# Expert outputs weighted before they are stored, and added in DRAM, instead of gathered and mixed at the end

### Which function is being tuned?

```python
def _L0_ffn_ref(hidden_states, gate_w, experts_w1, experts_w2, shared_gate_up, shared_down):
    ...
    router_logits = x @ gate_w.T
    probs = jax.nn.softmax(router_logits, axis=-1)
    topk_w, topk_idx = jax.lax.top_k(probs, K)            # K = 6, E = 64
    topk_w = topk_w / jnp.sum(topk_w, axis=-1, keepdims=True)
    combine = jnp.sum(jax.nn.one_hot(topk_idx, E, dtype=x.dtype) * topk_w[..., None], axis=1)
    h = jax.nn.silu(jnp.einsum('th,eih->tei', x, experts_w1))   # 176 hidden
    y = jnp.einsum('tei,ehi->teh', h, experts_w2)
    routed_out = jnp.einsum('teh,te->th', y, combine)
    gu = x @ shared_gate_up.T
    g, u = jnp.split(gu, 2, axis=-1)
    shared_out = jax.nn.silu(g) * u @ shared_down.T
    return (routed_out + shared_out).reshape(orig_shape)

x = x + jnp.tanh(g_xattn[0]) * attention(_layernorm(x), ctx, ...)
x = x + jnp.tanh(g_ffn[0]) * _L0_ffn_ref(_layernorm(x), ...)
```

### What does the change do?

- The row of a token in `slots` now carries its six logits less the largest one, and its own number instead of six row numbers.
- For each pair VectorE picks the logit of the tile's expert, and ScalarE takes its exponential (`weigh`) and scales the output with it when it copies it to `y_sb`.
- `routed` is gone. Two arrays of 1,152 rows (`sums`) take its place: the first tile of a pair is added into `sums[0]` and the second into `sums[1]`, by indirect DMAs with `compute_op=ALU.add`. Rows without a token go to 128 spare rows behind the 1,024, so all 128 rows of each tile are written.
- A scatter waits until the scatter of the pair before into the same array has landed.
- The two arrays are zeroed by two DMAs from ScalarE's queue at steps 88 and 89 of the attention stage.
- At the end both arrays are loaded in two halves; VectorE adds the two halves, and scales by the common factor (`e6s`) while it adds to the residual. All eight shared-expert blocks are added by VectorE. The output is stored in two halves.

```diff
@@ -39,7 +39,9 @@
     FAR = 8192
     CAP = NT
     RR = 4
-    RW = T + 2 * K
+    RW = T + 2 * K + 1
+    SINK = NT
+    ACC = NT + P
 
     es = ExitStack()
     with es:
@@ -54,7 +56,7 @@
         k_parts = nc.dram_tensor("k_parts", [B, 3, P, T], F32).ap()
         mask_rows = nc.dram_tensor("mask_rows", [B, 8, T], F32).ap()
         slots = nc.dram_tensor("slots", [E * CAP + P, RW], F32).ap()
-        routed = nc.dram_tensor("routed", [NT * K, T], F32).ap()
+        sums = [nc.dram_tensor(f"sums{n}", [ACC, T], F32).ap() for n in range(2)]
 
 
         x_sb = sb("x_sb", [P, B, T])
...
@@ -98,14 +101,14 @@
         slot_u = sb("slot_u", [P, B, 8], U32)
         g_idx = sb("g_idx", [P, OVER + 1], U32)
         t_sel = sb("t_sel", [P, 2, 8])
-        t_min = sb("t_min", [P, 2])
+        t_min = sb("t_min", [P, RR, 2])
+        e_w = sb("e_w", [P, RR, 2])
         tri = sb("tri", [P, P], F16)
         tri_f = sb("tri_f", [E, E])
         ones16 = sb("ones16", [P, P], F16)
         ones_f = sb("ones_f", [E, 1])
         e6 = sb("e6", [P, B, K])
         e6s = sb("e6s", [P, B])
-        ww = sb("ww", [P, B, K])
         n_e = sb("n_e", [E, 1])
         c128 = sb("c128", [E, 7])
         c_tmp = sb("c_tmp", [E, 7])
@@ -139,7 +142,7 @@
             probs = attention.enter_context(nc.sbuf_tensor("probs", [P, 4, 2 * TC * T], F32))
             o_sb = attention.enter_context(nc.sbuf_tensor("o_sb", [P, 2, 4, T], F32))
         with ExitStack() as late:
-            y6 = late.enter_context(nc.sbuf_tensor("y6", [P, B, K, T], F32))
+            y2 = late.enter_context(nc.sbuf_tensor("y2", [P, 2, B, T], F32))
         w_sb2 = sb("w_sb2", [P, WR, WP])
         s_h = sb("s_h", [P, SC, NT])
         s_th = sb("s_th", [P, 2, 512])
...
@@ -339,19 +344,14 @@
             number, half = {0: (1, 0), 2: (1, 1), 4: (2, 0), 6: (2, 1), 7: (4, 0), 1: (7, 0), 3: (6, 0), 5: (0, 0)}[b]
             return bank[number][:, half * T:half * T + T]
 
-        DOWN_ON_DVE = {0: 2, 2: 2, 4: 4, 6: 4, 7: 5}
+        DOWNS = {0: 2, 2: 2, 4: 4, 6: 4, 7: 5, 1: 6, 3: 7, 5: 8}
+        DOWNS_SOON = 6
 
         def expert_of(e, i, over):
             return over[i] if e.over() else e.tile(i)
 
         def first(e, n):
             return e.v < n
-
-        ON_PE = (1, 3, 5)
-
-        def mixed_by(b):
-            side = b in ON_PE
-            return mixed[side], sum((b2 in ON_PE) == side for b2 in range(b + 1))
 
         def ranks(eng, link, b):
             eng.wait_ge(top_done, b + 1)
@@ -520,13 +520,14 @@
                 sp.nop()
 
             sp.wait_ge(scattered, 1)
-            for b in range(B):
-                src = routed[b * P * K:(b + 1) * P * K, :].rearrange("(p k) t -> p k t", k=K)
-                sp.dma_start(y6[:, b, :, :], src).then_inc(y6_in[b], 16)
-            for b in range(B):
-                sp.wait_ge(*mixed_by(b))
-                sp.dma_start(out[:, b, :], x_sb[:, b, :]).then_inc(stored, 16)
-            sp.wait_ge(stored, 16 * B)
+            for h in range(2):
+                for n in range(2):
+                    src = sums[n][0:NT, :].rearrange("(p b) t -> p b t", b=B)
+                    sp.dma_start(y2[:, n, 4 * h:4 * h + 4, :], src[:, 4 * h:4 * h + 4, :]).then_inc(y2_in[h], 16)
+            for h in range(2):
+                sp.wait_ge(mixed, 4 * h + 4)
+                sp.dma_start(out[:, 4 * h:4 * h + 4, :], x_sb[:, 4 * h:4 * h + 4, :]).then_inc(stored, 16)
+            sp.wait_ge(stored, 16 * 2)
 
 
         @block.gpsimd
@@ -574,15 +575,17 @@
             link(pool.memset(v_pad[:, :, :, :, D:D + 1], 1.0))
             pool.iota(iota_e[:], pattern=[[1, E]], base=0, channel_multiplier=0, allow_small_or_imprecise_dtypes=True).then_inc(consts, 1)
             pool.iota(iota_c[:], pattern=[[P, B + 1]], base=0, channel_multiplier=1, allow_small_or_imprecise_dtypes=True).then_inc(consts, 1)
-            pool.iota(xn[:, :, T + K:RW], pattern=[[K * P, B], [1, K]], base=-FAR, channel_multiplier=K, allow_small_or_imprecise_dtypes=True).then_inc(consts, 1)
+            pool.iota(xn[:, :, T + 2 * K], pattern=[[1, B]], base=0, channel_multiplier=B, allow_small_or_imprecise_dtypes=True).then_inc(consts, 1)
             pool.iota(iota_p[:], pattern=[[0, 1]], base=0, channel_multiplier=1, allow_small_or_imprecise_dtypes=True).then_inc(consts, 1)
+            pool.iota(sink[:, 0:1], pattern=[[0, 1]], base=SINK, channel_multiplier=1, allow_small_or_imprecise_dtypes=True).then_inc(consts, 1)
+            pool.iota(sink[:, 1:2], pattern=[[0, 1]], base=-SINK, channel_multiplier=-1, allow_small_or_imprecise_dtypes=True).then_inc(consts, 1)
             pool.memset(t_sel[:], 0.0).then_inc(consts, 1)
             pool.memset(g_off[:, B, :], float(FAR * B))
             pool.iota(g_off[:, 0:B, :], pattern=[[P, B], [CAP, E]], base=0, channel_multiplier=1, allow_small_or_imprecise_dtypes=True).then_inc(consts, 1)
             pool.iota(c128[:], pattern=[[P, 7]], base=P, channel_multiplier=0, allow_small_or_imprecise_dtypes=True).then_inc(consts, 1)
             pool.iota(iota_q[:], pattern=[[1, NOV]], base=0, channel_multiplier=0, allow_small_or_imprecise_dtypes=True).then_inc(consts, 1)
             pool.memset(prod[:], 0.0).then_inc(z_row_done, 1)
-            pool.wait_ge(consts, 9)
+            pool.wait_ge(consts, 11)
             pool.sem_inc(consts, 1)
 
             pool.memset(q_st[2][:, :, :].bitcast(F32), 0.0).then_inc(zeroed[2], 1)
@@ -643,12 +646,16 @@
                 for i in range(2):
                     pool.wait_ge(idx, e.tile(i) + 1)
                     pool.wait_ge(y_done, e.tile(i) + 1)
+                    if first(e, 1):
+                        pool.wait_ge(sums_zeroed, 32)
+                    else:
+                        pool.wait_ge(y_out[y_ring(Pair(e.v - 1), i)], 16 * (Pair(e.v - 1).use(2) + 1))
                     pool.sem_inc(pool_steps, 1)
                     at = (2 * e.r + i) % 8
                     pool.indirect_dma_start(
-                        out=routed, out_offset=bass.IndirectOffsetOnAxis(ap=s_idx[:, at:at + 1], axis=0),
-                        in_=y_sb[:, y_ring(e, i), :], in_offset=None, bounds_check=NT * K - 1,
-                        oob_is_err=False).then_inc(y_out[y_ring(e, i)], 16)
+                        out=sums[i], out_offset=bass.IndirectOffsetOnAxis(ap=s_idx[:, at:at + 1], axis=0),
+                        in_=y_sb[:, y_ring(e, i), :], in_offset=None, bounds_check=ACC - 1,
+                        oob_is_err=True, compute_op=ALU.add).then_inc(y_out[y_ring(e, i)], 16)
 
             def patch(i, done):
                 pool.sem_inc(pool_steps, 1)
@@ -678,9 +685,9 @@
                     pool.wait_ge(v_y, i + 1)
                     pool.sem_inc(pool_steps, 1)
                     pool.indirect_dma_start(
-                        out=routed, out_offset=bass.IndirectOffsetOnAxis(ap=s_idx[:, 0:1], axis=0),
-                        in_=y_sb[:, 0, :], in_offset=None, bounds_check=NT * K - 1,
-                        oob_is_err=False).then_inc(v_out, 16)
+                        out=sums[0], out_offset=bass.IndirectOffsetOnAxis(ap=s_idx[:, 0:1], axis=0),
+                        in_=y_sb[:, 0, :], in_offset=None, bounds_check=ACC - 1,
+                        oob_is_err=True, compute_op=ALU.add).then_inc(v_out, 16)
                     pool.wait_ge(v_out, 16 * i + 16)
                     pool.sem_inc(v_free, 1)
             with pool.Else():
@@ -739,7 +746,10 @@
 
             heads = slots[0:E * CAP, :].rearrange("(e p) w -> p e w", p=CAP)[0:P]
             act.wait_ge(z_row_done, 1)
+            none = q_lane(0, 0, 1).rearrange("p (o w) -> p o w", o=1).to_broadcast([16, 9, HP * T])
             for a in range(STEPS + 2):
+                if a in SUMS_ZEROED_AT:
+                    act.dma_start(sums[a - SUMS_ZEROED_AT[0]].rearrange("(p n r) t -> p n (r t)", p=16, n=9), none).then_inc(sums_zeroed, 16)
                 if a in blanks_at:
                     n = 4 * blanks_at[a]
                     act.dma_start(heads[:, n:n + 4, :],
@@ -777,8 +787,8 @@
                         act.wait_ge(pv_done, (p - 4) // 2 + 1)
                     act.activation(probs[:, p % 4, 0:1024], score[p % 2][:, :], ACT.Exp, scale=1.0 / ROOT).then_inc(exp_done, 1)
             shared_tanh(0)
-            act.wait_ge(soft, 1)
-            act.activation(e6[:, :, :], e6[:, :, :], ACT.Exp).then_inc(softd, 1)
+            act.wait_ge(soft, B)
+            act.activation(e6[:, :, :], xn[:, :, T + K:T + 2 * K], ACT.Exp).then_inc(softd, 1)
 
 
             def take_x(e):
@@ -795,19 +805,20 @@
                 act.activation(th[:, e.r % 2, :], bank[3 + e.r % 2][:, 0:3 * P], ACT.Tanh, scale=0.5).then_inc(th_done, 1)
 
             def take_y(e):
+                act.wait_ge(e_done, e.v + 1)
                 for i in range(2):
                     act.wait_ge(s2, e.tile(i) + 1)
                     if not first(e, 2):
                         act.wait_ge(y_out[y_ring(e, i)], 16 * e.use(2))
```

(104 more changed lines are left out.)

### What does the profiler show before the change?

The page is one execution under the profiler, slowest core; times in us unless marked ns, Lnnn a source line. Parts: engine busy times, 40 slices in busy tenths (PEclk is TensorE's granted clock), DMA queues, the critical chain, the costliest instruction groups (busy, mean ns, idle before and its releaser), DMA issues.

```text
span 387.4 us, 6789 instructions
## 1 busy us (share of the span) xinstructions
PE 325.8 (84%) x2211; PEld 234.0 (60%) x2211; DVE 237.7 (61%) x690; ACT 163.5 (42%) x283; POOL 190.0 (49%) x242
## 2 busy tenths in 40 slices
PE   3058799497699999888686979999999999999954
PEld 1036466355375656554333448888888888888843
DVE  5748978376578787764347756545454645453376
ACT  5001177263355665566401124444444445453062
POOL 7865203025176868687455623455545454545200
PEclk9759999799889999999969999999999999999989
DMA  4899988556450529959661247999999644421595
GB/s 153 250 277 283 287 285 274 174 170 181 133 169 28 182 82 327 405 234 329 237 230 63 107 141 203 314 316 323 321 326 306 216 102 138 120 66 48 172 420 181
DMA packets 41715, 83.04 MB, mean 214 GB/s; under 512 B 6519, under 2 KB 31104, under 8 KB 40648
## 3 DMA queue, kind: packets, MB, share of 16 engines
q1 hardware_dynamic: 24720, 55.99, 44.6%
q10 hardware_dynamic: 11392, 13.46, 11.1%
q0 software_dynamic: 5568, 13.16, 9.0%
HBM read 54.03 MB, written 30.65 MB: 219 GB/s over the span
## 4 chain that ended last, share of the span: by engine, by line
PE 59%; DMA 16%; DVE 11%; SPq 5%; issue 3%; POOL 3%; ACT 1%; ACTq 1%; POOLq 0%; DVEq 0%
PE score L1330 8%; PE b L1202 5%; PE score L1220 5%; PE score L1334 5%; PE score L1170 5%; PE b L1236 5%; PE score L1348 4%; PE b L1348 4%; PE b L1318 4%; PE score L1349 4%; PE b L1349 4%; DVE mx L966 3%; DMA y<-routed 3%; DMA q_st<-nm 3%; DMA q_st<-q_parts 3%
## 5 line engine op out<-in xcount | busy, mean ns | idle before, releaser
L966 DVE TENSOR_REDUCE mx<-b 128x2 f32<-128x512 f32 x128 | 82.8, 683 | 33.2 <-PE b L1202 33.1
L648 POOL DMA_INDIRECT routed<-y_sb,s_idx x66 | 64.2, 973 | 66.0 <-DVE s_idx L1054 32.7
L778 ACT ACTIVATE probs<-score 128x1024 f32<-128x1024 f32 x64 | 65.2, 1023 | 56.6 <-PE score L1220 56.4
L1202 PE MATMUL b<-k_st,q_st 126*128 126x256 f32 x256 | 61.2, 342 | 23.3 <-DMA q_st<-q_parts 18.0
L1202 PEld LDWEIGHTS b<-k_st,q_st 126*128 126x128 f32 x256 | 42.5, 204 | 47.2 <-DMA q_st<-q_parts 18.8
L612 POOL DMA_INDIRECT slots<-xn,slot_u x48 | 47.8, 996 | 24.1 <-issue 18.0
L1220 PE MATMUL score<-q_st,k_st 128*128 128x512 f32 x128 | 42.9, 420 | 2.4 <-DMA q_st<-nm 2.4
L1075 DVE SCALAR_TENSOR_TENSOR hs<-th,score 128x256 f32<-128x256 f32 x33 | 13.9, 422 | 48.2 <-ACT th L795 45.5
L1236 PE MATMUL b<-probs,v_pad 128*32 128x256 f32 x512 | 35.4, 395 | 0.9 <-ACT o_sb L772 0.9
L1330 PE MATMUL score<-xe,w_sb 128*128 128x128 f32 x264 | 34.9, 275 | 0.3 <-ACT xe L788 0.3
L1330 PEld LDWEIGHTS score<-xe,w_sb 128*128 128x128 f32 x264 | 32.1, 192 | 0.6 <-issue 0.6
(11 more groups left out here) (177 smaller groups left out, 541.0 us busy)
## 6 DMA issues: line engine op xcount, KB each, us to landing
w_sb<-in_w_pair SPq DMA_DIRECT2D x32, 736.0 KB, 6.3
slots<-prod ACTq DMA_DIRECT2D x16, 536.0 KB, 5.7
rows<-slots SPq DMA_DIRECT2D x32, 268.0 KB, 5.0
y<-routed SPq DMA_DIRECT2D x8, 768.0 KB, 8.9
k_st<-k_parts SPq DMA_DIRECT2D x32, 128.0 KB
q_st<-q_parts SPq DMA_DIRECT2D x24, 128.0 KB
k_parts<-high SPq DMA_DIRECT2D x8, 256.0 KB, 3.4
routed<-y_sb,s_idx POOLq DMA_INDIRECT x66
```

The lines of the kernel that those rows point to most:

```text
L648: pool.indirect_dma_start(out=routed, out_offset=bass.IndirectOffsetOnAxis(ap=s_idx[:, at:at + 1], axis=0), in_=y_sb[:, y_ring(e, i), :], ...
L778: act.activation(probs[:, p % 4, 0:1024], score[p % 2][:, :], ACT.Exp, scale=1.0 / ROOT).then_inc(exp_done, 1)
L966: dve.tensor_reduce(mx[:, b % 2, :, h % 2 * HP + h // 2], bank[a_bank[a]].rearrange("p (c s) -> p c s", c=TC), AX.X, ALU.max).then_inc(max ...
L1202: last = mm(bank[a_bank[a]][:, c * T:(c + 1) * T], q_st[b % 3][0:AROWS, h % 2 * HP + h // 2, c * P:(c + 1) * P], k_st[b % 3][0:AROWS, h // ...
```

### How fast was the old version?

| | us |
|---|---|
| median of 3 runs | 389.78 |
| lowest and highest | 387.05 and 392.43 |
| the profiled execution | 389.31 |
| its span in the trace | 387.4 |

### What happened to the run time?

The edit cost 17.1% of the run time.

The changed kernel takes 456.14 us (median of 4 runs, 454.71 to 457.74) against 389.17 us for the kernel before on the same chip: a ratio of 1.1713, 95% interval 1.1615 to 1.1812. It is slower by 67 us.

The account below looks back on a forecast made before the run. TensorE set the expert stage's pace at 3.84 us a pair; after the change one scatter landing would be the floor while weights load. 390 - 10 + 24 + 2 = 406, put at 402 us, range 380 to 420.

Parts of the forecast that it names:

- the serial wait: Expert stage while weights load: one scatter landing becomes a pair's floor, 5.2 to 5.6 us for about 15 pairs, +24 us.
- the additions: Expert stage scatters: reading the destination, with the sunk rows now written, adds perhaps 2 us there and at the last landing.
- the zeroing of the sums: Zeroing the two arrays was said to fit into idle time, with no term in the sum.
- a landing that would shrink further: Expert stage: landings may shrink more under thinner traffic, so the likeliest case was put at 402 us instead of 406.
- The way to a faster kernel that it named: Landing falls to about 4 us while weights load, wait costs next to nothing: 381 us; faster by over 2%: chance 0.23.
- Even an add that reads its destination should stay near or under 3.84 us: Expert stage once weights are in: an adding scatter's landing should stay near or under TensorE's 3.84 us a pair.
- the extra rows: Expert stage scatters: writing all 128 rows shares the perhaps 2 us put down for it and the destination read.
- The end gets 10 us shorter: After the last landing: 2 MB come in instead of 6, so the end comes near 377, 10 us earlier.
- The extra exponentials on ScalarE: ScalarE's added exponentials were said to fit into idle time, with no term in the sum.

### Why was the prediction wrong?

The main cause is the serial wait: a scatter may be issued only when the scatter of the pair before into the same array has landed. That wait alone, added to the kernel before, took it from 386.62 to 428.37 us: +41.8, of the 67 us that the whole change cost. The prediction had the direction right and put this mechanism first. The time was wrong: 402 us, with a range up to 420, against 456.14. Three terms were too small: the wait by 17.8 us (+24 forecast, +41.8 measured), the additions by about 24 (2 forecast, 26.4 measured), and the zeroing of the sums, put at nothing, by 12.1.

**The serial wait is the main cause: right, but too small.** The prediction said that the landing becomes a floor for the pace of the pairs, 5.2 to 5.6 us while weights are loaded, for 15 pairs, +24 us. With four arrays instead of two, so that a scatter waits only for the one two pairs back while all adds remain, the changed kernel took 399.55 us, 56.6 less than its 456.14 (this kernel leaves out the zeroing of the two extra arrays and their part of the final sum). The landing itself had been estimated well: 5.2 us median with the wait alone, against 6.1 for a scatter before, with the traffic down from 315 to 205 GB/s. The sum of the prediction gave 406 us; it was lowered to 402 for a landing that would shrink further, and that didn't come. The way to a faster kernel that it named, a landing of about 4 us and a wait that costs next to nothing, didn't either.

The step that failed is that the landing, a floor, was taken for the pace. The period of such a chain is the landing and the time until GpSimd issues the next scatter, and that is 0.9 us: with the wait alone, VectorE starts on a landing at 326.86, and GpSimd's issue comes at 327.77. So the pace was 6.18 us, not 5.4, and 6.51 in the changed kernel. The trace of before had the number:

```profile
346.76 0.38 ACT L802 ACTIVATE y_sb<-b 128x256 f32<-128x256 f32 x1 [0.56 <-PE b L1349]
...
347.99 0.97 POOL L648 DMA_INDIRECT routed<-y_sb,s_idx  x1 [1.59 <-DVE s_idx L1054]
```

ScalarE finishes an output tile at 347.14 and GpSimd issues its scatter 0.85 us later. (The row names VectorE's row numbers as what released it, but a register move of GpSimd for this scatter starts at 347.2, ahead of VectorE's instruction at 347.64.)

The second half of the expert stage, once all weights are in, where the wait was to cost nothing, had a share too: with the wait alone, 35.2 of the expert part's 41.0 us were lost up to the first scatter of pair 16, and 5.8 behind it, where some landings took up to 4.6 us.

The Trainium skill ("DMA: Bandwidth & Descriptors", Rules for kernel authors) says that an accumulating DMA reads its destination and writes it later, that another write in between is lost, and that one has to wait for the earlier DMA's semaphore. By that, the wait can't be dropped while two scatters may touch the same rows of an array; no run here tried it. The run with four arrays took the sharing between neighbouring pairs away instead.

**"Even an add that reads its destination should stay near or under 3.84 us": right for the landing, wrong for the pair.** Once the weights are in, an adding scatter lands 3.96 us after the start of its issue in the pair looked at, 3.8 in the median, of which 1.54 us is the issue. A plain one of as many rows takes 2.4 us in the median, with an issue of 0.97. The landing is near 3.84, but with the 0.9 us to the next issue, left out here too, the pair takes 4.82 us, so the second half lost time as well. With plain writes in place of adds, which form no sum, and the waits kept, the second half ran at 3.86 us and the whole kernel took 429.77 us: the additions cost 26.4 us under the wait (24.6 in the traces' expert part, 16.3 of it in the second half). The prediction had 2 us for them and for the extra rows. Without the wait the additions cost far less: with four arrays the expert part is 10.7 us longer than before. The extra rows are at most a small part: with the rows that hold no token skipped, the paces were 6.57 and 4.75 us, against 6.51 and 4.82.

**"The zeroing of the sums fits into idle time": wrong.** The two zeroing DMAs alone, added to the kernel before, cost 12.1 us (398.70 against 386.62, ratio interval 1.028 to 1.041). Their start coincides with the load of the next batch's keys and queries. In the changed kernel four issues of that load take 7.66 us where the same four take 2.42 a batch later, and TensorE stands still for 10.27 us. Behind that gap its granted clock is 0.50, the lower level. That ScalarE's queue had room didn't help: the zeroing ran beside a load that TensorE waits for, and took 43.5% of the DMA engines' time from 125 to 150 us.

**"The end gets 10 us shorter": right.** From VectorE's first operation behind the last landing to the end it was 25.1 us before and 15.1 after, with 2 MB loaded in place of 6, as forecast.

**The extra exponentials on ScalarE: no cost seen.** With four arrays the second half of the expert stage runs at 3.83 us a pair with them in place, as before the change.

A sum can be tested without the additions: 386.62 + 41.8 (wait) + 12.1 (zeroing) - 10.1 (end) = 430.4 us, and the changed kernel with plain writes, which has all three, took 429.77. The additions are the rest, +26.4 to 456.14. They rest on one run, and the two times come from comparisons in which the kernel before took 386.62 and 389.17 us, so some 2.5 us of them may belong to that difference.

### What carries over to other kernels?

When a change makes a DMA wait for the one before, write down the period of the whole loop: issue, landing under the traffic of that stage, and the time from the landing to the next issue. Compare it with the pace of the bounding engine, in each half of the stage. Scatters into separate arrays in turn keep the adds and lose the chain; even so the kernel took 399.55 us against 386.62, and what zeroing and summing the extra arrays costs wasn't measured. Before a bulk DMA is called free, look at which loads start in the same microseconds and who waits for them.

### What did the runs show of the hardware?

- An indirect DMA that adds took 1.54 us to issue on GpSimd, with 128 rows as with the spare ones skipped; a plain one took 0.97 us. With no weights loading, the median landing was 3.8 us after the start of the issue with adds and 2.4 us without.
- 24 adding scatters made 3,282 packets for 3.00 MB, and 23 plain ones 1,105 for 3.02 MB; an adding one took about three times the engine time (17.5 against 5.7 us, summed over the engines).
- GpSimd issued a scatter 0.85 to 0.9 us after what it waited for, whether that was a landing or ScalarE's copy. VectorE and ScalarE started within 0.06 us of each other on the same landing. Most of the 0.9 us lies inside GpSimd: a register move of the same source line starts 0.7 to 0.8 us ahead of the issue (327.4 and 328.16 in the changed kernel, 347.2 and 347.99 before). What takes that time the traces don't show.
- While two zeroing DMAs of 1,152 KB each ran (12.2 us to land, 43.5% of the DMA engines' time from 125 to 150 us), four issues of another queue's load took 7.66 us instead of 2.42.
